# The third token tile of an expert cut from 128 rows to 64

**Trace summary.** How to read it: one execution, slowest core, us unless ns; L and a number is a source line. 1 busy time by engine, 2 the same in 40 slices (tenths; PEclk the granted TensorE clock), 3 DMA queues, 4 the chain that set the end, 5 groups by cost and what they waited for, 6 DMA issues and landing times.

```text
span 184.7 us, 4541 instructions
## 1 busy us (share of the span) xinstructions
PE 163.7 (89%) x1617; PEld 142.1 (77%) x1617; DVE 126.1 (68%) x324; ACT 112.0 (61%) x263; POOL 85.6 (46%) x95
## 2 busy tenths in 40 slices
PE   6899999879996959999999989999989999998700
PEld 6666668779886847989889979889979997987600
DVE  1285789787199899844989973998982995591000
ACT  2357686796991773747768846768945764841200
POOL 4002153633580406045848828848827603736360
PEclk9999999999969996999999999999999999999985
DMA  6689900016139898364769985769975310532541
GB/s 146 188 254 372 311 4 4 0 63 175 33 79 361 291 325 261 124 201 57 240 180 262 255 259 69 201 183 270 280 239 82 58 22 0 62 62 34 59 54 15
DMA packets 25396, 28.33 MB, mean 153 GB/s; under 512 B 4938, under 2 KB 20498, under 8 KB 25362
## 3 DMA queue, kind: packets, MB, share of 16 engines
q1 hardware_dynamic: 19490, 21.08, 35.3%
q0 software_dynamic: 4464, 6.26, 19.7%
q10 hardware_dynamic: 1408, 0.54, 1.3%
HBM read 21.67 MB, written 6.21 MB: 151 GB/s over the span
## 4 chain that ended last, share of the span: by engine, by line
PE 48%; DVE 15%; ACT 13%; DMA 8%; issue 7%; POOL 3%; POOLq 1%; DVEq 0%; ACTq 0%
PE bank L1403 20%; PE bank L1395 12%; DVE wlo L996 7%; ACT whi L493 5%; DMA xg<-xn_rows,ids 4%; PE bank L1165 3%; ACT shared L562 3%; DMA out_rows<-xs 2%; PE bank L1205 2%; PE bank L1217 2%; DMA xn_rows<-comb 2%; POOL xg L763 2%; DVE xs L1078 2%; PE bank L1194 1%; PE bank L1181 1%
## 5 line engine op out<-in xcount | busy, mean ns | idle before, releaser
L562 ACT ACTIVATE shared<-bank,b_sb 128x256 f32<-128x256 f32 (+1 forms) x96 | 35.9, 441 | 23.4 <-PE bank L1395 8.4
L782 POOL DMA_INDIRECT out_rows<-sim,ids x16 | 27.7, 1730 | 36.5 <-ACT sim L586 29.4
L996 DVE SCALAR_TENSOR_TENSOR wlo<-stage,whi 128x1024 f16<-128x1024 f32 x32 | 37.7, 1219 | 7.2 <-POOL one L791 3.7
L493 ACT ACTIVATE whi<-stage 128x1024 f16<-128x1024 f32 x32 | 31.9, 1053 | 0.0
L1165 PE MATMUL bank<-ones 128*128 128x128 bf16 x317 | 24.5, 233 | 1.8 <-POOL ident L672 1.7
L763 POOL DMA_INDIRECT xg<-xn_rows,ids x16 | 18.9, 1183 | 13.7 <-issue 8.8
L1165 PEld LDWEIGHTS bank<-ones 128*128 128x128 bf16 x317 | 21.2, 106 | 5.1 <-issue 2.9
L1403 PE MATMUL bank<-whi,xs 128*128 128x256 f16 x128 | 21.6, 273 | 0.5 <-ACT sim L586 0.5
L1403 PE MATMUL bank<-whi,xn 128*128 128x256 f16 x128 | 21.6, 273 | 0.0
L1395 PE MATMUL bank<-xhi,whi 128*128 128x256 f16 x64 | 17.4, 273 | 1.4 <-DVE xlo L1058 1.4
L1395 PE MATMUL bank<-sim,wlo 128*128 128x256 f16 x64 | 18.3, 286 | 0.0
(11 more groups left out here) (174 smaller groups left out, 375.0 us busy)
## 6 DMA issues: line engine op xcount, KB each, us to landing
stage<-in_L_ffn_w SPq DMA_DIRECT2D x64, 256.0 KB, 4.6
xs<-in_x SPq DMA_DIRECT2D x4, 256.0 KB, 7.6
xn_rows<-xn SPq DMA_DIRECT2D x4, 256.0 KB, 2.6
out_rows<-xs SPq DMA_DIRECT2D x4, 256.0 KB, 3.8
xn_rows<-xg SPq DMA_DIRECT2D x1, 528.0 KB, 7.8
out_rows<-xg SPq DMA_DIRECT2D x1, 512.0 KB, 8.8
out_rows<-sim,ids POOLq DMA_INDIRECT x23, 4.0
ctx_sb<-in_ctx ACTq DMA_DIRECT2D x1, 256.0 KB, 4.3
```

The lines of the kernel that those rows point to most:

```text
L493: nc.scalar.activation(whi[:, e, which, r], w_stage(i)[:, r], ACT.Copy, scale=W_SCALE).then_inc(hi_ok, 1)
L562: return nc.scalar.activation(dst, src, ACT.Gelu_apprx_tanh, bias=b1_sb[:, e * FC + f:e * FC + f + 1], scale=1.0 / (X_SCALE * W_SCALE))
L782: pool.indirect_dma_start(out=out, out_offset=rows_of(e * JT + t), in_=ysb[:, t, :], in_offset=None, compute_op=ALU.add).then_inc(added, 16)
L996: v.scalar_tensor_tensor(out=wlo[:, e, which, r], in0=w_stage(i)[:, r], scalar=W_SCALE, in1=whi[:, e, which, r], op0=ALU.mult, op1=ALU.sub ...
```

**Old kernel.**

| | us |
|---|---|
| median of 3 runs (lowest, highest) | 186.65 (185.97, 186.87) |
| the profiled execution, its own time | 186.43 |
| its span in the trace | 184.7 |
| TensorE (PE) busy | 163.7 (89%) |
| TensorE weight loads (PEld) busy | 142.1 (77%) |
| VectorE (DVE) busy | 126.1 (68%) |
| ScalarE (ACT) busy | 112.0 (61%) |
| GpSimd (POOL) busy | 85.6 (46%) |

**Task.**

```python
x = x + tanh(g_xattn) * attention(layernorm(x), ctx)
xn = layernorm(x)
probs = softmax(xn @ gate_w + gate_b)              # 8 experts
weights, selected = top_k(probs, 2)                # normalised to sum 1
comb[n, e] = weights where expert e is selected, else 0
h = gelu(einsum('nd,edf->enf', xn, w1) + b1)
y = einsum('enf,efd->end', h, w2) + b2
x = x + tanh(g_ffn) * einsum('ne,end->nd', comb, y)
```

**Patch.** A third tile holds 64 rows (`T3`). Its matmuls, transposes, gelus, splits, gather and add go over 64 tokens. The gelus of all eight slices of F now have a place of their own in `shared`, so that the splits go in two pairs of four slices instead of four pairs of two. Counts of tiles become counts of 64-row units. Tokens past 320 of one expert go to the general loop, still in tiles of 128 rows; before it, the first 64 rows of each third tile's list are pointed at padding.

```diff
+    T3 = P // 2
...
+        x3h = neggamma[:, 0:T3].bitcast(F16).rearrange("p (c t) -> p c t", c=DC)
+        x3l = neggamma[:, P:P + T3].bitcast(F16).rearrange("p (c t) -> p c t", c=DC)
...
+        h3act = shared[:, :].rearrange("p (s f t) -> p s f t", s=2, f=FC // 2)
...
-        PEEL = 3
+        PEEL = 2
...
+        def units_of(eng, counts, e):
+
+            return eng.snap((counts[e // 4] >> (5 * (e % 4))) & 31, min_val=2, max_val=TOP)
+
+        def has_third(eng, counts, e):
+            return units_of(eng, counts, e) > 2 * P // T3 + 2
...
             def third_gelus(e):
 
-                for q in range(FC // 2):
-                    act.wait_ge(h3_mm, 4 * e + q + 1)
-                    if q >= 2:
-                        act.wait_ge(hsplit3_ok, 4 * e + q - 1)
-                    else:
-                        act.wait_ge(hsplit_ok, 4 * min(e + 1, E - 1) + 3 + q)
-                    for r in range(2):
-                        gelu(e, 2 * q + r, hact[:, q % 2, r, 0:P], bank[q][:, r * P:r * P + P]).then_inc(act3_ok, 1)
+                for f in range(FC):
+                    if f % 2 == 0:
+                        act.wait_ge(h3_mm, 4 * e + f // 2 + 1)
+                    if f % 4 == 0:
+                        act.wait_ge(hsplit_ok, 4 * min(e + 1, E - 1) + 3 + f // 4)
+                    gelu(e, f, h3act[:, f // 4, f % 4, 0:T3],
+                         bank[f // 2][:, f % 2 * T3:f % 2 * T3 + T3]).then_inc(act3_ok, 1)
...
-                pool.indirect_dma_start(out=xg3, out_offset=None, in_=xn_rows,
-                                        in_offset=rows_of(e * JT + 2)).then_inc(xg3_in, 16)
+                pool.indirect_dma_start(out=xg3[0:T3, :], out_offset=None, in_=xn_rows,
+                                        in_offset=rows_of(e * JT + 2, T3)).then_inc(xg3_in, 16)
...
-                    for q in range(FC // 2):
-                        dve.wait_ge(act3_ok, FC * e + 2 * q + 2)
-                        high(h3hi, q, P).then_inc(hhi3_ok, 1)
-                        dve.wait_ge(hhi3_ok, 4 * e + q + 1)
-                        low(h3lo, h3hi, q, P).then_inc(hsplit3_ok, 1)
+                    for k in range(2):
+                        f = slice(4 * k, 4 * k + 4)
+                        dve.wait_ge(act3_ok, FC * e + 4 * k + 4)
+                        v.tensor_scalar(h3hi[:, f, 0:T3], h3act[:, k, :, 0:T3], H_SCALE, None,
+                                        ALU.mult).then_inc(hhi3_ok, 1)
+                        dve.wait_ge(hhi3_ok, 2 * e + k + 1)
+                        v.scalar_tensor_tensor(out=h3lo[:, f, 0:T3], in0=h3act[:, k, :, 0:T3], scalar=H_SCALE,
+                                               in1=h3hi[:, f, 0:T3], op0=ALU.mult,
+                                               op1=ALU.subtract).then_inc(hsplit3_ok, 1)
...
-            def second_product(e, f, o, hi, lo, t):
+            def second_product(e, f, o, hi, lo, t, n=P):
 
                 for k, (ht, wt) in enumerate(((hi, whi), (hi, wlo), (lo, whi))):
-                    m = pe.matmul(bank[o][:, 0:D], ht[:, f, t * P:t * P + P], wt[:, e, 1, f * D:f * D + D],
+                    m = pe.matmul(bank[o][0:n, 0:D], ht[:, f, t * P:t * P + n], wt[:, e, 1, f * D:f * D + D],
                                   start=(f == 0 and k == 0), stop=(f == FC - 1 and k == 2))
...
-                    first_product(e, q, P, x3hi, x3lo).then_inc(h3_mm, 1)
+                    first_product(e, q, T3, x3h, x3l).then_inc(h3_mm, 1)
...
-                    if f % 2 == 0:
-                        pe.wait_ge(hsplit3_ok, 4 * e + f // 2 + 1)
-                    m = second_product(e, f, 4, h3hi, h3lo, 0)
+                    if f % 4 == 0:
+                        pe.wait_ge(hsplit3_ok, 2 * e + f // 4 + 1)
+                    m = second_product(e, f, 4, h3hi, h3lo, 0, T3)
```

More of the change, by code:

```diff
@@ L145, in gated_block @@
         ntf = sb("ntf", [1, E], F32)
-        pow16 = sb("pow16", [1, E], F32)
+        powu = sb("powu", [1, E], F32)
         npow = sb("npow", [1, E], F32)
@@ L280, in gated_block @@
         added3 = sem("added3")
+        upper_ok = sem("upper_ok")
         more_idx = sem("more_idx")
@@ L321, in gated_block @@
         block = es.enter_context(nc.Block())
+        TOP = N // T3 + 2
         def tile_counts(eng):
-            return [eng.value_load(packed[0:1, i:i + 1], min_val=0, max_val=(JT << 12) + (JT << 8) + (JT << 4) + JT)
+            return [eng.value_load(packed[0:1, i:i + 1], min_val=0, max_val=sum(TOP << (5 * k) for k in range(E // 2)))
                     for i in range(2)]
         def more_tiles(eng, counts):
-            full = sum(12 << (4 * i) for i in range(E // 2))
-            return eng.snap((counts[0] & full) + (counts[1] & full), min_val=0, max_val=2 * full)
+            beyond = sum(24 << (5 * i) for i in range(E // 2))
+            return eng.snap((counts[0] & beyond) + (counts[1] & beyond), min_val=0, max_val=2 * beyond)
+        def units_of(eng, counts, e):
+            return eng.snap((counts[e // 4] >> (5 * (e % 4))) & 31, min_val=2, max_val=TOP)
+        def has_third(eng, counts, e):
+            return units_of(eng, counts, e) > 2 * P // T3 + 2
         def tiles_of(eng, counts, e):
-            return eng.snap((counts[e // 4] >> (4 * (e % 4))) & 15, min_val=0, max_val=JT)
+            return eng.snap((units_of(eng, counts, e) + 1) >> 1, min_val=0, max_val=JT + 1)
         @block.sync
@@ L557, in third_high @@
                 act.wait_ge(xg3_t, e + 1)
-                nc.scalar.activation(x3hi[:, :, :].rearrange("p c t -> p (c t)"), bank[7][:, 0:D], ACT.Copy,
+                nc.scalar.activation(x3h[:, :, :].rearrange("p c t -> p (c t)"), bank[7][:, 0:DC * T3], ACT.Copy,
                                      scale=X_SCALE).then_inc(x3hi_ok, 1)
@@ L575, in gelus @@
                         if e >= 2:
-                            act.wait_ge(hsplit3_ok, 4 * (e - 1) - 1 + q)
+                            act.wait_ge(hsplit3_ok, 2 * (e - 2) + 1 + q)
                     for r in range(2):
@@ L604, in third_rows_back @@
                     act.wait_ge(added3, 16 * e)
-                nc.scalar.activation(ysb3, bank[4][:, 0:D], ACT.Copy, scale=wcol3[:, e % 2:e % 2 + 1]).then_inc(y3_ok, 1)
+                nc.scalar.activation(ysb3[0:T3, :], bank[4][0:T3, 0:D], ACT.Copy,
+                                     scale=wcol3[0:T3, e % 2:e % 2 + 1]).then_inc(y3_ok, 1)
             def second_half(e):
-                with act.If(tiles_of(act, counts, e) > 2):
+                with act.If(has_third(act, counts, e)):
                     third_gelus(e)
@@ L647, in _ @@
             second_half(E - 1)
-            act.wait_ge(hsplit3_ok, 4 * E)
+            act.wait_ge(hsplit3_ok, 2 * E)
             tile = act.alloc_register("act_tile")
@@ L652, in _ @@
                 for e in range(E):
-                    tiles_e = tiles_of(act, counts, e)
-                    with act.If(tiles_e > PEEL):
-                        with act.Fori(PEEL, JT) as j:
+                    with act.If(units_of(act, counts, e) > (2 * P + T3) // T3 + 2):
+                        tiles_e = tiles_of(act, counts, e)
+                        with act.Fori(PEEL + 1, JT + 1) as j:
                             with act.If(tiles_e > j):
@@ L752, in _, with rows_of @@
             pool.wait_ge(meta_ok, 1)
-            def rows_of(col):
-                return bass.IndirectOffsetOnAxis(ids[:, col:col + 1].bitcast(U32), 0)
+            def rows_of(col, n=P):
+                return bass.IndirectOffsetOnAxis(ids[0:n, col:col + 1].bitcast(U32), 0)
             def gather_pair(e):
@@ L786, in scatter_third @@
                 pool.wait_ge(y3_ok, e + 1)
-                pool.indirect_dma_start(out=out, out_offset=rows_of(e * JT + 2), in_=ysb3, in_offset=None,
+                pool.indirect_dma_start(out=out, out_offset=rows_of(e * JT + 2, T3), in_=ysb3[0:T3, :], in_offset=None,
                                         compute_op=ALU.add).then_inc(added3, 16)
@@ L806, in _ @@
             scatter(E - 1)
-            with pool.If(tiles_of(pool, counts, E - 1) > 2):
+            with pool.If(has_third(pool, counts, E - 1)):
                 scatter_third(E - 1)
@@ L812, in _ @@
             with pool.If(more_tiles(pool, counts) > 0):
+                pool.wait_ge(added, 32 * E)
+                pool.wait_ge(added3, 16 * (E - 1))
+                pg.iota(ids[0:T3, :].rearrange("p (e j) -> p e j", e=E)[:, :, 2], [[0, E]], base=N,
+                        channel_multiplier=1).then_inc(upper_ok, 1)
+                pool.wait_ge(upper_ok, 1)
                 for e in range(E):
-                    tiles_e = tiles_of(pool, counts, e)
-                    with pool.If(tiles_e > PEEL):
-                        with pool.Fori(PEEL, JT) as j:
+                    with pool.If(units_of(pool, counts, e) > (2 * P + T3) // T3 + 2):
+                        tiles_e = tiles_of(pool, counts, e)
+                        with pool.Fori(PEEL + 1, JT + 1) as j:
```

(59 more changed lines are left out.)

**After the run.** The kernel now needs 3.6% less time.

The changed kernel takes 179.56 us in the median (177.82 to 181.79), the kernel before 186.37 us beside it (184.62 to 187.33): the ratio is 0.9638, with a 95% interval of 0.9596 to 0.9679, so 6.0 to 7.5 us less. The forecast was 181.1 us. No expert has over 320 tokens: both profiles show 1617 matmuls, so the general loop does nothing.

What follows compares the result with a forecast made beforehand. TensorE, almost without a gap in the expert stage, was taken to bound the kernel. About 0.8 us from first products plus 0.6 us from waits gave 1.4 us per third, four times 5.6 us: 181.1 us, range 179.2 to 184.0.

Steps and rivals of the forecast that it cites:

- 1.4 us per third: Expert stage: what each third tile saves, from narrower first products and a wait that goes; four times, 5.6 us.
- 0.8 us of narrower first products: TensorE, a third's 48 first products: 64 columns at about 28 ns save 1.3 us, of which about 0.8 is left.
- 0.6 us of a wait that goes: Before a third's second products: free gelu slots end the lockstep, VectorE does two pairs of splits, not four; about 0.6 us.
- a wait of the last quarter: A third's first products: last quarter waits until ScalarE frees its bank at 102.53, so they end at about 102.9.
- a third's 24 second products save nothing: TensorE, second products of a third: they stream 256 weight columns as before, so no time is saved.
- Gathers and adds of half the rows lie off the path: Indirect transfers of a third: moving half the rows was claimed to lie off the path.
- The way to the slower side: General loop: one expert over 320 tokens, its rest serial after all else, about 15 us, ending near 196 us; slower 0.16.

**Why the prediction was right, and which term it left out.**

The main cause of the 6.8 us is that every third tile takes less of TensorE's time, in a stage in which TensorE hardly waits: around three of the four thirds, the first products and the 72 second products fell from 11.21, 11.22 and 11.10 us to 9.79, 9.78 and 9.82. A second cause, at the end of the kernel, is one add of padding that became shorter: the time from the last matmul to the end fell from 10.29 to 8.24 us.

- **1.4 us per third was forecast, and it was 1.28 to 1.44 in those three.** It was added up from 0.8 us of narrower first products and 0.6 us of a wait that goes. In the third that the forecast worked from, they gave 0.97 and 0.46 us, the latter a wait that cost 0.67 less 0.21 of new costs. So the mechanism was right, and that the sum is so close is partly luck, since two small misses cancel. In the fourth third it was only 0.81 us in the two profiles, because the old one took 10.54 us there: TensorE came to it late, after 2.05 us of waiting for a gather and 3.4 us at half clock, and found VectorE's and ScalarE's work done. In a run of the old third without the half clock and with 1.1 us less of that wait (the kernel before with one add at the end shortened) the same stretch took 11.83 us. Which of the two did it was not separated.
- **The first products save about 1 us, not 0.8.** They were to go at 28 ns each, with a wait of the last quarter until ScalarE's gelus of the pair free its PSUM bank. They go at 29.4 ns, and the wait came as foreseen, but for 0.3 us instead of 0.5: 1.66 to 1.74 us instead of 2.68. That it is the columns was shown by streaming the 64 columns twice with all else at 64 rows: 2.68 us again, and 3.9 us more over the four thirds. The Trainium skill, "TensorE: Matmul & The Clock Gate", section "Back-to-back issue gap", gives N / 2.4 + 2.5 ns as the gap of an isolated matmul at full clock, 29.2 ns for 64 columns as an estimate; the trace has 29.4 ns in a stream in which each matmul has its own weight load. The same section gives some 81 ns for a stream of 128 columns in which each has its own weight load; the trace has 56 ns (2.68 us for 48), and there the measurement decides.
- **The wait in front of the second products is gone, as forecast.** With separate places for all eight gelu results, but 128 rows, the 72 second products took 7.86 us instead of 8.53, and the kernel 183.54 us beside 186.17. With 64 rows but the old lockstep (gelus and splits in four pairs over two places, so that a later gelu waits for an earlier split), they took 8.72 us instead of the 8.08 of the whole change, and the kernel 182.39 us. Before these runs the two parts were thought to depend on each other, the narrow products alone only lengthening the wait; that did not hold. They nearly add up: 0.67 and 0.79 us alone, 1.42 together in one third. With 64 rows the gelus and splits behind VectorE's weight splits took 1.95 us instead of 2.47, which is one reason that TensorE's idle time in front of them grew only from 0.50 to 0.57 us.
- **That a third's 24 second products save nothing was nearly right: they cost.** Each set takes 2.74 us instead of 2.62. The pair's 48 second products take 5.33 us instead of 5.24 up to what follows them, be it the third's second products or its transposes, and the two transposes take 0.27 instead of 0.22. Per third these costs are the 0.2 us by which 7.86 became 8.07; elsewhere they are most of the 0.53 us that the rest of the stage lost.
- **"Gathers and adds of half the rows lie off the path" is the step that failed.** It holds within the stage, where with the transfers alone back at 128 rows the later three thirds took 9.78 to 9.88 us, but not at the end. There GpSimd may send the last expert's two adds only when the add of the third ahead of them has landed. That add belongs to the seventh expert, which has no third and adds nothing but padding. In the run with the transfers alone back it landed after 4.09 us instead of 3.10, and the time from the last matmul to the end of the span was 10.28 us instead of 8.24. With this one add back at 128 rows in the changed kernel the time was 9.8 us there, and the kernel 181.32 us. With this one add at 64 rows in the kernel before it was 8.2 us instead of 10.3, and the kernel 183.13 us beside 186.11. In all eight profiles the last expert's adds begin 0.74 to 0.75 us after this landing. The forecast took the gathers and adds for one group and never looked at which of them comes last; with about 2 us for it, it would have been near 179 us.
- **The way to the slower side did not come.** No expert has over 320 tokens.

Together, 5.0 to 6.1 us in the stage (from the third pair's transposes to the last matmul 104.9 to 105.3 us in two runs with the old third, 99.2 to 99.9 in three with the new one) and 1.1 to 2.1 us at the end (8.2 to 8.7 us instead of 9.8 to 10.3) are 6.1 to 8.2 us, against a measured 6.0 to 7.5. Ahead of that, executions differ by themselves (those of the kernel before from 184.62 to 187.33 us), as in the gather of the third pair, for which TensorE waited 0.9 us in one run with the old third and 2.05 us in another.

Open is half of the end or more. By the two runs of the single add, it sets when the last adds start: 1.2 us after the last matmul with 128 rows in the changed kernel, 0.3 us with 64 rows in the kernel before. But the very last add, whose size never changed, is also done earlier: from the end of its issue to the end of the span it takes 4.4 to 4.8 us in the runs with the small add and 5.2 to 5.8 us in those with the large one. That is its own transfer: it lands 3.8 to 4.1 us after its start in the four runs with the small add, and 4.9 to 5.1 us in three with the large one, the fourth having no record of it. Why was not tried.

**What to carry to other kernels.**

In a stage where one engine hardly waits, price a smaller tile by that engine's pace at the new width, and then look for the buffer whose release sets the next start; both are read from one timeline of one tile. Transfers that are off the path in a loop can be on it after the last turn: follow the order of one queue to the end, and ask what each wait there is for, above all for work that is done for padding only. Where the trace names a releaser that the code does not need, look for the landing that the code does wait for.

**What the runs showed of the hardware.**

- A matmul of 64 columns with its own load of 128x128 f16 weights goes at 29.4 ns, one of 128 columns at 56 ns: in these streams the load sets no floor at either width.
- A narrower stationary operand was not cheaper here. In the profile after, the loads of the third's second products, 128x64, take 110 ns each, where those of 128x128 take 98. The records of loads overlap, so the cost is read from the pace: 24 matmuls with 128x64 take 2.74 us instead of 2.62. That the load and not the matmul costs this was not separated.

```profile
L1420 PEld LDWEIGHTS bank<-neggamma,wlo 128*128 128x128 f16 x64 | 5.7, 98 | 0.0
...
L1428 PEld LDWEIGHTS bank<-wlo,x2T 128*64 128x64 f16 x32 | 3.5, 110 | 0.0
```

  The Trainium skill, "TensorE: Matmul & The Clock Gate", section "Weight-path perf modes — Fast Weight Load (FWL) and DoubleRow", has the fast weight load only for a full 128 columns; the trace agrees in direction.
- The granted clock fell to half (1.2 GHz) in the profile before for 3.4 us, shortly after TensorE had been idle for 2.05 us waiting for a gather. The 24 products there took 4.29 us instead of 2.62. The stretch behind took 10.54 us, against 11.83 in a run of the old third without the dip and with a gather wait of 0.93 us. So 1.67 us of the dip and 1.1 us of the gather together came back in part, 1.29 us, as waits that TensorE no longer had: what delays an engine ahead of a wait can cost less than its own stretch shows.
